# Conditioning over eight batches: another order of each engine's pieces within a batch step, and other lags

## What was changed

Each engine's `step` is a flat list of pieces in a new order, and `conditioning` runs it for b from -1 to B + 1. GpSimd's step now holds six drives and two adds of the next batch. ScalarE's step ends with three `weighted` pieces of the next batch. `z_out`, `logits_in`, `shared_b_in` and `shared_b_out`, which stood at the end of the step after their batch's traces, stand at the beginning of the step after that. TensorE's `x1T_in` is one step later, `wg_in` is one piece and not two halves, and on VectorE `shared_b` stands ahead of `pick`. The arithmetic, the tiles and the buffers are the same. The old bodies of `step` are left out of the diff.

```diff
@@ -349,33 +349,22 @@
         group(g, False)
     group(E0 // 2 - 1, True)
-def ahead(work, b, p, d, front, middle):
-    if d < D - 2:
-        if middle:
-            work(b, p, d + 2)
-    elif front:
-        work(b + 1, 1 - p, d + 2 - D)
+def on(n):
+    return 0 <= n < B
+def ahead(n):
+    return 0 < n < B
 def added(b, d):
     return level((D - 1) * b + d - 1)
-def conditioning(eng, first, step):
+def conditioning(first, step):
     first()
-    step(0, 0, True, True, True, False, False)
-    step(0, 1, True, True, True, True, False)
-    for i in range(1, B // 2 - 1):
-        step(i, 0, True, True, True, True, True)
-        step(i, 1, True, True, True, True, True)
-    step(B // 2 - 1, 0, False, True, True, True, True)
-    step(B // 2 - 1, 1, False, False, True, True, True)
-    step(B // 2, 0, False, False, False, True, True)
-    step(B // 2, 1, False, False, False, False, True)
+    for b in range(-1, B + 2):
+        step(b)
...
@@ -455,27 +455,23 @@
+        if on(b - 2):
+            row_in(b - 2)
+        if ahead(b + 1):
+            m_load(b + 1, 0)
+        if on(b - 2):
+            z_store(b - 2)
+        if ahead(b + 1):
+            m_load(b + 1, 1)
+        if on(b - 2):
+            row_store(b - 2)
+    conditioning(c_first, c_step)
...
@@ -615,29 +609,52 @@
+    def step(b):
+        if on(b):
+            drive_of(b, 6)
+        if on(b):
+            add_trace(b, 3)
+        if on(b):
+            drive_of(b, 7)
+        if on(b + 1):
+            drive_of(b + 1, 0)
+        if on(b - 1):
+            rstd_of(b - 1)
+        if on(b):
+            add_trace(b, 4)
+        if on(b + 1):
+            drive_of(b + 1, 1)
+        if on(b):
+            add_trace(b, 5)
+        if on(b):
+            add_trace(b, 6)
+        if on(b + 1):
+            drive_of(b + 1, 2)
+        if on(b):
+            add_trace(b, 7)
+        if on(b + 1):
+            drive_of(b + 1, 3)
+        if on(b + 1):
+            add_trace(b + 1, 1)
+        if on(b + 1):
+            drive_of(b + 1, 4)
+        if on(b + 1):
+            add_trace(b + 1, 2)
+        if on(b + 1):
+            drive_of(b + 1, 5)
+        if b == B:
+            pool.wait_ge(c_som, level(B - 1))
+            pool.drain()
+            for r in range(RING):
+                o = G.memset(wdb[r][0:P - FR, :], 0.0)
+            o.then_inc(e_pad, 1)
     def front_only():
-        drive_of(0, 0, 0)
+        pool.wait_ge(b_oa, level(2 * E0 - 1))
         G.memset(hsB[0:P - FR, :], 0.0).then_inc(c_pad, 1)
-        drive_of(0, 0, 1)
+    conditioning(front_only, step)
...
@@ -888,41 +905,61 @@
+    def step(b):
+        if b == B + 1:
+            last_step()
+            return
+        if ahead(b):
+            soma_out(b)
+        if on(b - 2):
+            z_out(b - 2)
+        if on(b):
+            weighted(b, 3)
+        if on(b - 2):
+            shared_b_out(b - 2)
+        if ahead(b + 1):
+            x1T_out(b + 1)
+        if on(b):
+            weighted(b, 4)
+        if on(b - 2):
+            shared_out(b - 2)
+        if ahead(b + 1):
+            h1_out(b + 1)
+        if on(b - 2):
+            exponentials(b - 2)
+        if on(b):
+            weighted(b, 5)
+        if ahead(b + 1):
+            t8_out(b + 1)
+        if on(b - 1):
+            gate_out(b - 1)
+        if on(b):
+            weighted(b, 6)
+        if on(b):
+            weighted(b, 7)
+        if ahead(b + 1):
+            wg_out(b + 1)
+        if on(b + 1):
+            weighted(b + 1, 0)
+        if on(b + 1):
+            weighted(b + 1, 1)
+        if on(b + 1):
+            weighted(b + 1, 2)
+    def last_step():
+        z_out(B - 1)
+        shared_b_out(B - 1)
+        exponentials(B - 1)
+        shared_out(B - 1)
     def front_only():
...
-        t8_out(0, 0)
+        t8_out(0)
...
-        soma_out(0, 0)
-        weighted(0, 0, 0)
-        weighted(0, 0, 1)
-        x1T_out(1)
+        soma_out(0)
+    conditioning(front_only, step)
...
@@ -1300,45 +1337,58 @@
+    def step(b):
+        if b == B + 1:
             dve.drain()
             last_share()
             return
+        if on(b):
+            scan_unit(b, 0)
+        if on(b - 2):
+            shared_b(b - 2)
+        if on(b):
+            scan_unit(b, 1)
+        if on(b - 2):
+            pick(b - 2)
+        if on(b - 2):
+            shared_a(b - 2)
+        if ahead(b + 1):
+            ctx_scan(b + 1)
+        if on(b):
+            scan_unit(b, 2)
+        if on(b - 2):
+            route_weights(b - 2)
+        if on(b):
+            scan_unit(b, 3)
+        if on(b - 1):
+            gate_soma(b - 1)
+        if on(b):
+            scan_unit(b, 4)
+        if ahead(b + 1):
+            gate_in(b + 1)
+        if on(b):
+            scan_unit(b, 5)
+        if on(b - 1):
+            stats(b - 1)
+        if on(b):
+            scan_unit(b, 6)
+        if on(b - 1):
+            normalise(b - 1)
+        if on(b - 2):
+            finish(b - 2)
+        if on(b):
+            scan_unit(b, 7)
+    conditioning(front_only, step)
...
@@ -1582,8 +1627,9 @@
-        if front:
+    def shared_b_in(q):
+        pe.wait_ge(c_zT, level(q))
+        if q + 2 < B:
             pe.wait_ge(c_so, level(q + 2))
         pe.wait_ge(c_hsA, level(q - 1))
...
@@ -1638,55 +1684,52 @@
+    def step(b):
+        if b == B + 1:
+            logits_in(B - 1)
+            shared_b_in(B - 1)
             last_share()
             return
+        if ahead(b + 1):
+            x1T_in(b + 1)
+        if on(b - 2):
+            shared_b_in(b - 2)
+        if on(b - 2):
+            logits_in(b - 2)
+        if on(b - 2):
+            shared_a_in(b - 2)
+        if ahead(b + 1):
+            h1_in(b + 1)
+        if on(b - 1):
+            temp_in(b - 1)
+        if ahead(b + 1):
+            t8_in(b + 1)
+        if ahead(b + 1):
+            wg_in(b + 1)
+        if on(b - 1):
+            out_in(b - 1)
+        if ahead(b + 1):
+            soma_in(b + 1)
+        if on(b - 2):
+            down_in(b - 2)
+        if on(b - 1):
+            z_in(b - 1)
...
     def front_only():
         pe.wait_ge(b_oa, level(2 * E0 - 1))
-        x1T_in(1, 0, 1)
+    conditioning(front_only, step)
```

More of the change, by code:

```diff
@@ L418, in _, with c_load @@
             wait_moved(sp, b_put[0], E0 - 1, 64)
[L420 to L423, removed]
+            def c_load(n):
+                sp.wait_ge(c_Tm, level(n - 2))
+                sp.dma_start(x1t[n % 2], x1_rows[n * S:(n + 1) * S, :].rearrange("(t p) c -> p t c", p=P)).then_inc(c_in[n % 2], 16)
             def e_load(e):
@@ L439, in c_first, with row_in, z_store, row_store @@
             def c_first():
-                c_load(0, 0)
-                c_load(0, 1)
+                c_load(0)
+                c_load(1)
                 m_load(0, 0)
                 m_load(0, 1)
[L445 to L448, removed]
+            def row_in(q):
+                sp.wait_ge(c_fin, level(q - 1))
+                sp.dma_start(xr[:, :, :], x1_rows[q * S:(q + 1) * S, :].rearrange("(t p) c -> p t c", p=P)).then_inc(c_xr, 16)
+            def z_store(q):
+                sp.wait_ge(c_zr, level(q))
+                sp.dma_start(z_rows[q * S:(q + 1) * S, :].rearrange("(t p) c -> p t c", p=P), zrow[:, :, :]).then_inc(c_zst, 16)
+            def row_store(q):
+                sp.wait_ge(c_fin, level(q))
+                sp.dma_start(out[q * S:(q + 1) * S, :].rearrange("(t p) c -> p t c", p=P), ost[:, :, :]).then_inc(c_ost, 16)
+            def c_step(b):
+                if b > -1 and on(b + 2):
+                    c_load(b + 2)
                 if b == 1:
@@ L476, in c_step @@
                         e_load(e)
-            conditioning(sp, c_first, c_step)
+                if ahead(b + 1):
[7 more added lines that the diff above has]
+            conditioning(c_first, c_step)
             for e in range(RING, E1):
@@ L584, in rstd_of @@
                 pool.wait_ge(c_no, level(q - 1))
-                settle(pool, tally)
                 G.tensor_scalar(veps1[:, :], mv1[:, :, 1], 4 * EPS, None, ALU.add)
@@ L589, in rstd_of, with drive_of @@
                 G.tensor_tensor(rstd1[:, :], veps1[:, :], mhalf[:, :], ALU.pow).then_inc(c_rs, 1)
-            def drive_of(b, p, d):
+            def drive_of(b, d):
                 n = D * b + d
@@ L599, in drive_of, with add_trace @@
                                 md[d // HD][:, d % HD, :].unsqueeze(1).to_broadcast([P, CT, S]), ALU.mult).then_inc(c_u, 1)
-            def add_trace(b, p, d):
+            def add_trace(b, d):
                 pool.wait_ge(c_scan, level(D * b + d))
                 pool.drain()
-                G.tensor_tensor(acc[p][:, :, :], acc[p][:, :, :], trace[((D - 1) * b + d - 1) % TRACES], ALU.add).then_inc(c_add, 1)
+                G.tensor_tensor(acc[b % 2][:, :, :], acc[b % 2][:, :, :], trace[((D - 1) * b + d - 1) % TRACES], ALU.add).then_inc(c_add, 1)
             def b_group(g, last):
@@ L635, in front_only @@
```

(131 more changed lines are left out.)

## The program it belongs to

```python
ctx = causal_ema(x, tau_ctx)
gate_in = jnp.concatenate([x, ctx], axis=-1)
wg = jax.nn.sigmoid(jnp.einsum('btc,ec->bte', gate_in, Wg) + bg)
gated = x * wg
h1 = jax.nn.gelu(jnp.einsum('btc,hc->bth', x, Wn1) + bn1, approximate=False)
mod = 0.5 + jax.nn.sigmoid(jnp.einsum('bth,dh->btd', h1, Wn2) + bn2)
traces = jax.vmap(lambda tau, m: causal_ema(gated * m[..., None], tau))(tau_raws, jnp.moveaxis(mod, -1, 0))
blend_w = jax.nn.softmax(blend, axis=0)
temporal = jnp.einsum('dbtc,dc->btc', traces, blend_w)
gate = jax.nn.sigmoid(jnp.einsum('btc,ec->bte', temporal, Wtemp) + btemp)
soma = jax.nn.gelu(jnp.einsum('btc,ec->bte', x, Wsoma) + bsoma, approximate=False)
out = jnp.einsum('btc,ec->bte', soma * gate, Wout)
...
logits = x.astype(jnp.float32) @ router_w.T
...
gu = x @ ws_gate_up
sg, su = (gu[:, :SF], gu[:, SF:])
shared = jax.nn.silu(sg) * su @ ws_down
```

## Where the time went without the edit

| | us |
|---|---|
| median of 3 runs | 1252.2 |
| lowest and highest | 1246.92 and 1252.47 |
| the profiled execution's own time | 1251.99 |
| its span in the profile | 1250.2 |

### Its profile

How to read it: one execution, slowest core, us unless ns; L and a number is a source line. 1 busy time by engine, 2 the same in 40 slices (tenths; PEclk the granted TensorE clock), 3 DMA queues, 4 the chain that set the end, 5 groups by cost and what they waited for, 6 DMA issues and landing times.

```text
span 1250.2 us, 15128 instructions
## 1 busy us (share of the span) xinstructions
PE 976.5 (78%) x4616; PEld 698.3 (56%) x4616; DVE 742.4 (59%) x1547; ACT 455.0 (36%) x811; POOL 665.0 (53%) x474
## 2 busy tenths in 40 slices
PE   5894079999999999875657778678657698888880
PEld 3673069998998999842224344344344365555550
DVE  1444656666665766416566666767774677666730
ACT  1221144635546445424343544444421032222230
POOL 1110224545535545238787586776872167777771
PEclk9765579999999999886878888898878799999995
DMA  2355714444444333232112231321311689998967
GB/s 65 114 164 186 270 44 104 87 92 109 88 113 84 88 72 52 51 101 76 44 68 73 88 118 56 105 89 69 124 55 39 225 212 250 257 253 242 259 105 147
DMA packets 90450, 151.22 MB, mean 121 GB/s; under 512 B 15816, under 2 KB 72848, under 8 KB 87248
## 3 DMA queue, kind: packets, MB, share of 16 engines
q1 hardware_dynamic: 55184, 95.46, 23.4%
q0 software_dynamic: 25104, 39.86, 17.4%
q10 hardware_dynamic: 10096, 15.10, 3.6%
HBM read 115.37 MB, written 43.42 MB: 127 GB/s over the span
## 4 chain that ended last, share of the span: by engine, by line
PE 47%; POOL 12%; issue 10%; DVE 10%; DMA 8%; POOLq 4%; DVEq 3%; ACT 2%; ACTq 0%
PE bank L1497 14%; PE bank L1482 13%; DMA out<-ys,slots 5%; POOL acc L604 5%; PE bank L1509 5%; PE bank L1598 4%; POOLq L603 3%; DMA odd_rows<-ys,slots 2%; POOL xg L650 2%; DVE body L1150 2%; POOL odd_rows L657 2%; POOL out L657 2%; PE bank L1404 2%; PE bank L1581 2%; PE bank L1467 1%
## 5 line engine op out<-in xcount | busy, mean ns | idle before, releaser
L801 ACT ACTIVATE h_raw<-bank,b 128x512 f32<-128x512 f32 x128 | 88.1, 688 | 168.8 <-PE bank L1482 166.5
L1150 DVE TENSOR_TENSOR_SCAN body<-bank,body 128x512 f32<-128x512 f32 x112 | 129.7, 1207 | 30.1 <-POOL acc L604 27.2
L1497 PE MATMUL bank<-w_hi,h_hi 128*128 128x256 f32 x512 | 144.6, 282 | 0.1
L1105 DVE TENSOR_TENSOR h_lo<-h_raw,h_hi 128x512 fp32r<-128x512 f32 x128 | 87.2, 692 | 94.3 <-ACT h_hi L805 94.3
L1497 PE MATMUL bank<-w_lo,h_hi 128*128 128x256 f32 x512 | 142.4, 278 | 0.0
L1497 PE MATMUL bank<-w_hi,h_lo 128*128 128x256 f32 x512 | 142.3, 278 | 0.0
L604 POOL TENSOR_TENSOR acc<-acc,body 128x1024 f32<-128x1024 f32 x56 | 132.3, 2363 | 12.8 <-issue 11.0
L578 POOL DMA_INDIRECT x_rows<-ob,put x64 | 110.5, 1727 | 27.7 <-issue 14.6
L1482 PE MATMUL bank<-ex_hi,w_hi 128*128 128x512 f32 x256 | 100.6, 393 | 4.9 <-issue 4.9
L1482 PE MATMUL bank<-ex_hi,w_lo 128*128 128x512 f32 x256 | 101.6, 397 | 0.0
L1482 PE MATMUL bank<-ex_lo,w_hi 128*128 128x512 f32 x256 | 101.2, 395 | 0.0
(11 more groups left out here) (229 smaller groups left out, 2191.0 us busy)
## 6 DMA issues: line engine op xcount, KB each, us to landing
body<-in_mwp SPq DMA_DIRECT2D x46, 512.0 KB, 4.4
head<-in_mwp SPq DMA_DIRECT2D x18, 512.0 KB
w1s<-in_fW SPq DMA_DIRECT2D x8, 1024.0 KB, 4.8
w2s<-in_fW SPq DMA_DIRECT2D x8, 1024.0 KB, 5.3
md<-m_rows SPq DMA_DIRECT2D x8, 1024.0 KB, 4.8
body<-m_rows SPq DMA_DIRECT2D x8, 1024.0 KB, 5.6
z_rows<-zrow SPq DMA_DIRECT2D x8, 640.0 KB, 3.2
xt<-in_x SPq DMA_DIRECT2D x8, 512.0 KB
```

The costliest lines, as they stand in the source:

```text
L801: A.activation(h1_raw[f % 4][:, :], bank[:, 2 + f % 4, :], ACT.Gelu_apprx_tanh, bias=b1_0[:, bass.ds(e, 1), f]).then_inc(b_h, 1)
L1105: V.tensor_tensor(h1_lo[:, f, :], h1_raw[f % 4][:, :], h1_hi[:, f, :].bitcast(F32), ALU.subtract).then_inc(b_lo, 1)
L1150: o = V.tensor_tensor_scan(dst[:, c, :], decay[:, d:d + 1].to_broadcast([P, S]), drive[(D * b + d) % DRIVES][:, c, :], 0.0, ALU.mult, ALU.add)
L1497: o = T.matmul(rows4(6)[:, j, :], x[:, f, rows], w[q][:, f * H:(f + 1) * H], start=(f == 0 and n == 0), stop=(f == FT0 - 1 and n == 2))
```

## Expected

The prediction took the new step to be bounded by three engines needing 35 to 39 us each, likely 42 us. Six steps saving 49 us, plus the last stretch falling from 36.0 to about 33, gave some 52: 1200 us, between 1178 and 1230.

## On the chip

Change in run time: -6.0%.

The kernel took 1175.2 us (median of 4 runs, 1174.3 to 1177.9) against 1251.7 us: a ratio of 0.940, with a 95% interval from 0.937 to 0.943. The prediction was 1200 us within 1178 to 1230: the right way, and a gain that came out half as large again as forecast (76.5 us, not 52).

What follows compares the result with a forecast made beforehand.

Steps and rivals of the forecast that it cites:

- The 10 us wait of GpSimd for `weighted` should go: In each conditioning step, GpSimd's wait of up to 10.0 us for ScalarE's `weighted` was to leave GpSimd's path.
- ScalarE's `weighted` pieces issued ahead of the shared expert's tanh: On ScalarE, issuing `weighted` 3 and 4 before the tanh, where ScalarE stood up to 7.6 us, was to help remove GpSimd's wait.
- I take 42 us as the likely step: Conditioning's batch step was to fall from 50.1 to 42 us, saving about 8 us in each of six steps, 49 us.
- TensorE's 39 us as a bound: In the conditioning step, TensorE's busy time of about 39 us was taken as one of three engine bounds of 35 to 39.
- an allowance for VectorE's wait on rstd and for three drive and three trace buffers: In the new step, VectorE's wait for GpSimd's rstd and the few buffers were reasons to take 42 us; no separate size.
- The last stretch and the tail: Between last adds of batches 6 and 7, 36.0 us falls to about 33; from there to the first gather, 47.9 stays.
- The feared slower side: A new in-order wait keeps the step at 50 us and longer lags add about 10 to the tail: 1262 us; slower, chance 0.06.

## Afterwards

### Why the prediction was right in its direction and wrong in its size

**The main cause.** Before, a batch step (the time from one batch's last add to the next one's) was one serial loop of 50.1 us through TensorE, ScalarE, VectorE and GpSimd, from one batch's routing to the next, while no engine had more than about 39 us of work in it. The new order opens the loop, and the step falls to what VectorE needs beside a busy GpSimd, 38.4 us. Six steps of that are 70.0 of the 76.2 us by which the span fell. Two kinds of runs show it. With half of the matmuls of the shared expert's `shared_a_in`, a TensorE piece on the loop, left out, the steps of before that hold it fell from 50.7 to 47.6 us, and the step of after stayed at 38.4. And the same pieces in mixed orders took steps of 45 to 61 us with nearly the same busy time on VectorE and GpSimd.

Part of the loop's length was TensorE at its lower clock. Before, `shared_a_in` took 6.2 us and `soma_in` 5.3 on average in five steps, behind waits, at a granted clock of 0.87 over these steps; in after the same matmuls mostly took 3.70 and 3.60 us, at 0.97. That is some 4 of the 11.7 us that a step lost, an estimate from these pieces. The shorter waits came with the new order, and no run changes the clock without the order.

**"The 10 us wait of GpSimd for `weighted` should go": right.** The waits of GpSimd for ScalarE are gone from the list; what is left is 3.6 us in 191 us for VectorE's scans.

**The reason given for it, ScalarE's `weighted` pieces issued ahead of the shared expert's tanh: a part of it only.** With ScalarE's order put back alone the kernel took 1216.5 us, so that order is needed. With ScalarE's new order alone it took 1268.9 us, slower than the 1248.0 us of the kernel before on the same chip. The wait was one face of the loop; taken from `weighted` it turned up at another link, such as TensorE's gate projection (6.9 us) behind its output projection (5.3 us). With TensorE's order put back alone the kernel took 1277.1 us, and with VectorE's and GpSimd's put back together 1315.4, so the new orders belong together.

**"I take 42 us as the likely step": this term of the sum was mis-sized, and it is the step that failed.** It measured 38.4 us, so six steps saved 70 us and not 49. Two things stood behind the 42. One was TensorE's 39 us as a bound. That was busy time at a granted clock of 0.86 to 0.87, with pauses in the loop; in the new step the clock is 0.96 to 1.00 and the same matmuls take about 34 us, so TensorE bounds nothing. The other was an allowance for VectorE's wait on rstd and for three drive and three trace buffers. The trace shows next to nothing of either: VectorE is busy for 37 of 38 us, and in 191 us it waits 0.3 us for rstd. It was VectorE's own work that grew, from 35 to 37 us, by three instructions that get longer beside a busy GpSimd. With 38.4 us in it the sum would have come to about 1179 us; most of what is left to 1175.2 lies behind the first gather (3.7 us less), which the prediction left alone and which these runs don't explain.

**The last stretch and the tail: right.** Between the last adds of batches 6 and 7 33.7 us was measured for 33, and from the last add to the first gather 48.1 us for 47.9. The feared slower side, an in-order wait that keeps the step at 50 us with a longer tail, did not come: a batch's share that lags further still fits beside the chain of the last batch.

### What to carry to other kernels

Where several engines are each busy for 69 to 76% of a repeated step and none for more, follow the chain of waits once around: if it comes back to the same instruction one step later, the step is likely that loop's length; leaving out part of one piece on it tests this. Here it took the new orders of all four engines to open it in full: ScalarE's alone closed it elsewhere and made it longer (a step of 52.0 us). For the size of the gain, take the fullest engine's busy time as the floor, with TensorE at its time at the full granted clock. Here that was GpSimd's 36.5 us, and the step came out 1.9 us above it, as VectorE's work grew beside a busy GpSimd.

### What the runs showed of the hardware

Some of VectorE's instructions got longer beside GpSimd. From 690 to 790 us a product of two SBUF tiles (128x256 f32) took 0.40 us with half of GpSimd's adds left out, 0.89 us in the kernel before and 1.50 us in the kernel after; a copy to bf16 took 0.73, 0.77 and 1.50 us. In after the product at 726.97 us began while GpSimd was at work from 725.84 to 728.19 us, and it ended 0.28 us behind that; the same product at 877.22 us, with GpSimd idle, took 0.42 us. The scans, which read their factor from PSUM, took 1.20 to 1.21 us in all three kernels.

The Trainium skill, SBUF — State Buffer, section Who interferes with whom, says that VectorE and GpSimd share one pair of SBUF ports under an exclusive lock, which a VectorE instruction with two SBUF inputs also needs while GpSimd reads, and that one with a single SBUF input outside the two-port modes does not contend. These traces agree, with 1.50 us against 0.40 for the first kind and an unchanged 1.20 us for the scans. The copy to bf16 has one SBUF input and got longer all the same; no run here shows which mode it ran in.
